# Two buffers for the gate values, the second layer's state on GpSimd, and an earlier column in a graph network kernel

## The diff under test

Four things change. In the second layer's gates (product 3) GpSimd forms the state in four operations, where VectorE did it in three. `z`, `z_off`, `zh` and `h_new` get two buffers each, and `update` no longer waits for the state of the row before, but for that of two rows before; in the plan it no longer waits for `argument`. The double uses of column 0, D1(i, 0) for i from 2 on, move in the list from behind row 1's other uses to the front of row 1. The scheduler's table of durations is changed in two entries and has two more.

```diff
-US = {..., "block": 2.53, ...
-      "update": 0.95, "keep": 0.95, "tanh": 0.5, "state": 0.95, "y3": 0.5, "halves": 1.0, "hop": 0.2, "begin": 9.0}
+US = {..., "block": 2.49, ...
+      "update": 0.95, "keep": 0.95, "tanh": 0.5, "state": 0.95, "result": 2.7, "y3": 0.5, "halves": 1.0, "hop": 0.2, "begin": 9.0, "inputs": 8.0}
...
-        self.dma = 0.0
+        self.dma = US["inputs"]
...
             def update(at):
-                self.gates_free = at if product == 3 else NEVER
+                done.append(at)
+                self.gates_free = max(done) if product == 3 and len(done) == 2 else NEVER
                 self.later(at, "dve", "keep", arg, US["keep"])
 
             def tanh(at):
-                self.later(at, "act", "update", arg, US["update"], update)
-                self.later(at, "act", "tanh", arg, US["tanh"],
-                           lambda at: self.later(at, "dve", "state", arg, US["state"] + 0.45 * (product == 3), state))
-
+                done.append(at)
+                self.gates_free = max(done) if product == 3 and len(done) == 2 else NEVER
+                self.later(at, "act", "tanh", arg, US["tanh"], lambda at: self.later(at, "dve", "state", arg, US["state"], state)
+                           if product == 2 else self.later(at, "pool", "result", arg, US["result"]))
+
+            done = []
             self.gates_free = NEVER
-            self.later(after, "act", "reset", arg, US["reset"],
+            self.later(after - 0.3, "act", "update", arg, US["update"], update)
+            self.later(after - 0.5, "act", "reset", arg, US["reset"],
                        lambda at: self.later(at, "dve", "argument", arg, US["argument"], tanh))
...
         for r in range(NB):
-            todo += [("A1", r, k) for k in range(NB - 1, r - 1, -1)] + [("D1", r, r - 1)] * (r > 0)
-            todo += [("B", r, r)] + [("D1", i, r - 1) for i in range(r + 1, NB) if r]
+            column = [("D1", i, r - 1) for i in range(r + 1, NB) if r]
+            todo += column * (r == 1) + [("A1", r, k) for k in range(NB - 1, r - 1, -1)] + [("D1", r, r - 1)] * (r > 0)
+            todo += [("B", r, r)] + column * (r > 1)
...
-        z = sb("z", [P, B // 2])
-        z_off = sb("z_off", [P, B // 2])
-        zh = sb("zh", [P, B // 2])
+        z = [sb(f"z{i}", [P, B // 2]) for i in range(2)]
+        z_off = [sb(f"z_off{i}", [P, B // 2]) for i in range(2)]
+        zh = [sb(f"zh{i}", [P, B // 2]) for i in range(2)]
         n = [sb(f"n{i}", [P, B // 2]) for i in range(2)]
-        h_new = sb("h_new", [P, B // 2])
+        h_new = [sb(f"h_new{i}", [P, B // 2]) for i in range(2)]
...
             def update(e):
                 layer = GATES[e][0] - 2
                 act.wait_ge(g_reset, e + 1)
-                if e:
-                    act.wait_ge(g_state, e)
-                nc.scalar.activation(z[:, :], ps_z, ACT.Sigmoid, bias=bias[:, layer, 1:2])
-                nc.scalar.activation(z_off[:, :], ps_z, ACT.Sigmoid, bias=bias[:, layer, 2:3], scale=-1.0).then_inc(g_z, 1)
+                if e >= 2:
+                    act.wait_ge(g_state, e - 1)
+                nc.scalar.activation(z[e % 2][:, :], ps_z, ACT.Sigmoid, bias=bias[:, layer, 1:2])
+                nc.scalar.activation(z_off[e % 2][:, :], ps_z, ACT.Sigmoid, bias=bias[:, layer, 2:3], scale=-1.0).then_inc(g_z, 1)
...
+                if e >= 2:
+                    dve.wait_ge(g_state, e - 1)
                 for s, side in enumerate(SIDES):
-                    last = nc.vector.tensor_tensor(packed(zh[side, :]), packed(z[side, :]), piece(old, s), ALU.mult)
-                last.then_inc(g_step, 1)
+                    last = nc.vector.tensor_tensor(packed(zh[e % 2][side, :]), packed(z[e % 2][side, :]), piece(old, s), ALU.mult)
+                last.then_inc(g_keep, 1)
 
             def state(e):
-                product, row = GATES[e]
                 dve.wait_ge(g_n, e + 1)
-                nc.vector.tensor_tensor(n[e % 2][:, :], n[e % 2][:, :], z_off[:, :], ALU.mult).then_inc(g_step, 1)
+                nc.vector.tensor_tensor(n[e % 2][:, :], n[e % 2][:, :], z_off[e % 2][:, :], ALU.mult).then_inc(g_step, 1)
                 dve.wait_ge(g_step, STEPS_TO["state", e])
-                if e and GATES[e - 1][0] == 2:
-                    dve.wait_ge(g_back, FIRST_LAYER[e - 1] + 1)
-                    dve.wait_ge(g_halves, HALVES[GATES[e - 1][1]])
-                last = nc.vector.tensor_tensor(h_new[:, :], n[e % 2][:, :], zh[:, :], ALU.add)
-                if product == 2:
-                    last.then_inc(g_state, 1)
-                else:
-                    last.then_inc(g_step, 1)
-                    dve.wait_ge(g_step, STEPS_TO["state", e] + 1)
-                    x_row = x1[:, row, :, :].rearrange("p k c -> p (k c)")
-                    nc.vector.scalar_tensor_tensor(out=x_row, in0=h_new[:, :], scalar=0.0, in1=x_row,
-                                                   op0=ALU.max, op1=ALU.add).then_inc(g_state, 1)
+                dve.wait_ge(g_keep, KEPT[e])
+                if e >= 2 and GATES[e - 2][0] == 2:
+                    dve.wait_ge(g_back, FIRST_LAYER[e - 2] + 1)
+                    dve.wait_ge(g_halves, HALVES[GATES[e - 2][1]])
+                nc.vector.tensor_tensor(h_new[e % 2][:, :], n[e % 2][:, :], zh[e % 2][:, :], ALU.add).then_inc(g_state, 1)
...
+        @block.gpsimd
+        def _(pool):
+            def result(e):
+                row = GATES[e][1]
+                x_row = x1[:, row, :, :].rearrange("p k c -> p (k c)")
+                mine = RESULTS.index(e)
+                pool.wait_ge(g_n, e + 1)
+                pool.wait_ge(g_z, e + 1)
+                nc.gpsimd.tensor_tensor(n[e % 2][:, :], n[e % 2][:, :], z_off[e % 2][:, :], ALU.mult).then_inc(g_result, 1)
+                pool.wait_ge(g_result, 3 * mine + 1)
+                pool.wait_ge(g_keep, KEPT[e])
+                if e >= 2 and GATES[e - 2][0] == 2:
+                    pool.wait_ge(g_back, FIRST_LAYER[e - 2] + 1)
+                    pool.wait_ge(g_halves, HALVES[GATES[e - 2][1]])
+                nc.gpsimd.tensor_tensor(h_new[e % 2][:, :], n[e % 2][:, :], zh[e % 2][:, :], ALU.add).then_inc(g_result, 1)
+                pool.wait_ge(g_result, 3 * mine + 2)
+                nc.gpsimd.tensor_scalar(h_new[e % 2][:, :], h_new[e % 2][:, :], 0.0, None, ALU.max).then_inc(g_result, 1)
+                pool.wait_ge(g_result, 3 * mine + 3)
+                nc.gpsimd.tensor_tensor(x_row, x_row, h_new[e % 2][:, :], ALU.add).then_inc(g_state, 1)
```

More of the change, by code:

```diff
@@ L20 @@
 FIRST = ((15, 16), (12, 15), (8, 12), (0, 8))
-US = {"double": 3.46, "single": 1.74, "block": 2.53, "landing": 2.2, "project": 0.6, "turn": 0.65, "gates": 1.55,
+US = {"double": 3.46, "single": 1.74, "block": 2.49, "landing": 2.2, "project": 0.6, "turn": 0.65, "gates": 1.55,
       "back": 0.45, "flush": 0.75, "norm": 3.6, "root": 0.5, "h": 0.8, "turned": 1.5, "reset": 0.5, "argument": 0.95,
-      "update": 0.95, "keep": 0.95, "tanh": 0.5, "state": 0.95, "y3": 0.5, "halves": 1.0, "hop": 0.2, "begin": 9.0}
+      "update": 0.95, "keep": 0.95, "tanh": 0.5, "state": 0.95, "result": 2.7, "y3": 0.5, "halves": 1.0, "hop": 0.2, "begin": 9.0, "inputs": 8.0}
 NEVER = 1e9
@@ L38, in __init__ @@
     def __init__(self):
-        self.order = {"pe": [], "dve": [], "act": []}
+        self.order = {"pe": [], "dve": [], "act": [], "pool": []}
         self.uses, self.loads, self.groups, self.gates = [], [], [], []
-        self.free = {"pe": US["begin"], "dve": 0.0, "act": 0.0}
+        self.free = {"pe": US["begin"], "dve": 0.0, "act": 0.0, "pool": 0.0}
         self.bank_free = [0.0] * BANKS
@@ L232, in build @@
     for stage, e in plan.order["dve"]:
-        if stage in ("argument", "keep", "state"):
+        if stage in ("argument", "state"):
             steps += 1
             STEPS_TO[stage, e] = steps
-            steps += stage == "state" and GATES[e][0] == 3
+    KEPT = {e: i + 1 for i, e in enumerate(e for stage, e in plan.order["dve"] if stage == "keep")}
+    RESULTS = [e for stage, e in plan.order["pool"]]
     ctx = ExitStack()
@@ L355, in build @@
         g_n = sem("g_n")
+        g_keep = sem("g_keep")
+        g_result = sem("g_result")
         g_state = sem("g_state")
@@ L442, in halves_of_state @@
                 for s, side in enumerate(SIDES):
-                    last = nc.scalar.activation(piece(part[C:, GATES[e][1], :], s), packed(h_new[side, :]), ACT.Relu)
+                    last = nc.scalar.activation(piece(part[C:, GATES[e][1], :], s), packed(h_new[e % 2][side, :]), ACT.Relu)
                 last.then_inc(g_halves, 1)
@@ L651, in _ @@
                     state(arg)
+        @block.gpsimd
[17 more added lines that the diff above has]
+                nc.gpsimd.tensor_tensor(x_row, x_row, h_new[e % 2][:, :], ALU.add).then_inc(g_state, 1)
+            for stage, arg in plan.order["pool"]:
+                if stage == "result":
+                    result(arg)
         @block.tensor
```

(2 more changed lines are left out.)

## What the kernel has to compute

```python
h = jnp.maximum(_layernorm(x), 0.0)
x = x + (adj @ h) @ weight                      # product 1
h = jnp.maximum(_layernorm(x), 0.0)             # y2
def _ggc(x, adj, W, wih, whh, bih, bhh):
    m = adj @ (x @ W)
    gi = m @ wih.T + bih;  gh = x @ whh.T + bhh
    r = sigmoid(i_r + h_r);  z = sigmoid(i_z + h_z)
    n = tanh(i_n + r * h_n)
    return (1.0 - z) * n + z * x
h = relu(_ggc(h, adj, W1, ...))                 # product 2
return x + relu(_ggc(h, adj, W2, ...))          # product 3
```

## Baseline

| | |
|---|---|
| time, median of 3 runs | 1450.21 us (1449.74 to 1450.26) |
| the profiled execution: time, span | 1449.14 us, 1447.3 us |
| TensorE busy | 1411.5 us (98% of the span) |
| VectorE, ScalarE, GpSimd busy | 520.5 us (36%), 104.3 us (7%), 0.2 us (0%) |
| DMA traffic | 554.25 MB, of it 523 blocks of 1024 KB; 383 GB/s on average |
| the seven 1/40 slices after the first | 421, 421, 421, 422, 420, 422, 404 GB/s |
| L694 (double use), L699 (single use), matmuls | 781.5 us, 573.8 us, x3584 and x2560 |
| chain that ended last | TensorE 93%, DMA 5% |

### One profiled run, no edit

How to read it: one execution, slowest core, us unless ns; L and a number is a source line. 1 busy time by engine, 2 the same in 40 slices (tenths; PEclk the granted TensorE clock), 3 DMA queues, 4 the chain that set the end, 5 groups by cost and what they waited for, 6 DMA issues and landing times.

```text
span 1447.3 us, 16422 instructions
## 1 busy us (share of the span) xinstructions
PE 1411.5 (98%) x6884; PEld 477.5 (33%) x6884; DVE 520.5 (36%) x926; ACT 104.3 (7%) x251; POOL 0.2 (0%) x4
## 2 busy tenths in 40 slices
PE   5889999999999999999999999999999999999997
PEld 1223333333333333333333333333333333333332
DVE  6222121221213222333668633431422405011788
ACT  1000000000000000000022111110000101010133
POOL 0000000000000000000000000000000000000000
PEclk9999999999999999999999999999999999999999
DMA  9999999999999999999899999999999999978993
GB/s 379 421 421 421 422 420 422 404 402 373 422 375 371 414 379 371 380 382 344 292 389 422 421 421 421 399 363 399 383 358 422 359 416 362 412 282 313 413 420 130
DMA packets 78554, 554.25 MB, mean 383 GB/s; under 512 B 8721, under 2 KB 10897, under 8 KB 11409
## 3 DMA queue, kind: packets, MB, share of 16 engines
q1 hardware_dynamic: 78480, 553.20, 95.4%
HBM read 551.07 MB, written 2.10 MB: 382 GB/s over the span
## 4 chain that ended last, share of the span: by engine, by line
PE 93%; DMA 5%; SPq 1%; DVE 0%; issue 0%; ACT 0%; DVEq 0%; ACTq 0%
PE acc L694 53%; PE acc L699 35%; DMA raw<-in_blocks 5%; PE ps L745 1%; PE ps L739 1%; PE ps L741 1%; PE ps L721 1%; PE ps L709 1%; PE ps L751 0%; SPq L378 0%; DVE zh L613 0%; SPq L369 0%; DVE n L619 0%; DVE h_new L624 0%; DVE x L631 0%
## 5 line engine op out<-in xcount | busy, mean ns | idle before, releaser
L694 PE MATMUL acc<-raw,y 128*64 128x512 f32 x3584 | 781.5, 593 | 0.6 <-DMA raw<-in_blocks 0.6
L699 PE MATMUL acc<-raw,y 128*64 128x512 f32 x2560 | 573.8, 597 | 21.4 <-DMA raw<-in_blocks 21.4
L694 PEld LDWEIGHTS acc<-raw,y 128*64 128x64 f32 x3584 | 255.1, 137 | 499.0 <-issue 498.1
L699 PEld LDWEIGHTS acc<-raw,y 128*64 128x64 f32 x2560 | 178.6, 137 | 383.4 <-issue 351.2
L530 DVE TENSOR_TENSOR part<-acc,part 64x512 f32<-64x512 f32 x185 | 126.8, 685 | 257.8 <-PE acc L699 244.0
L531 DVE COPY part<-acc 64x512 f32<-64x512 f32 x19 | 13.0, 684 | 335.5 <-PE acc L694 330.6
L539 DVE TENSOR_TENSOR part<-acc,part 64x512 f32<-64x512 f32 x177 | 122.4, 692 | 6.1
L548 DVE TENSOR_TENSOR part<-acc,part 128x512 f32<-128x512 f32 x91 | 62.9, 692 | 171.6 <-PE acc L694 171.4
L405 ACT ACTIVATE st<-st 128x4 f32<-128x4 f32 x16 | 3.3, 205 | 699.6 <-DVE st L582 699.6
L413 ACT COPY mt<-ps 64x256 f32<-64x256 f32 x32 | 11.7, 367 | 355.6 <-PE ps L721 352.2
L420 ACT ACTIVATE r<-ps,bias 128x256 f32<-128x256 f32 x32 | 15.1, 473 | 134.4 <-PE ps L741 134.4
(11 more groups left out here) (63 smaller groups left out, 272.0 us busy)
## 6 DMA issues: line engine op xcount, KB each, us to landing
raw<-in_blocks SPq DMA_DIRECT2D x523, 1024.0 KB, 10.3
out_x<-x SPq DMA_DIRECT2D x16, 128.0 KB, 8.6
x<-in_x SPq DMA_DIRECT2D x1, 1024.0 KB, 9.0
x<-in_x SPq DMA_DIRECT2D x1, 512.0 KB, 6.9
x<-in_x SPq DMA_DIRECT2D x1, 384.0 KB, 5.3
consts<-in_consts SPq DMA_DIRECT2D x1, 288.0 KB, 3.0
part<-in_staged SPq DMA_DIRECT2D x1, 262.0 KB, 2.8
x<-in_x SPq DMA_DIRECT2D x1, 128.0 KB, 2.1
```

The costliest lines, as they stand in the source:

```text
L694: last = nc.tensor.matmul(bank[side, :], (y13, y2)[half][:, u["k"], kt, :], moving, start=opens and kt == 0, stop=closes and kt == KT - 1)
L699: last = nc.tensor.matmul(bank[side, :], (y13, y2)[half][:, u["k"], kt, :], moving, start=opens and kt < 2, stop=closes and kt >= KT - 2)
```

## Expected

TensorE, busy for 98% of the span, was taken as the bound, so only idle time at head and tail could be won. Gains of 7.5 and 1 us, 8.5 off 1450.2, gave 1441.7 us, between 1437.5 and 1447.5.

## On the chip

About level: a run takes 0.48% less time than it did.

The changed kernel takes 1443.24 us (median of 5 runs, 1442.97 to 1443.59) against 1450.21 us before. The ratio is 0.9952, with a 95% interval of 0.9937 to 0.9967. The profiled execution took 1442.97 us, with a span of 1441.2 us, 6.1 us shorter than before. The medians differ by 7.0 us and the profiled executions by 6.2, because the profiled executions lay 1.1 us (before) and 0.3 us (after) under their medians.

The account below looks back on a forecast made before the run.

Parts of the forecast that it names:

- both terms: The two summed gains: 7.5 us at the head, where blocks arrive too slowly, and 1 us at the tail.
- The forecast gain of the head: Rows 0 to 2: column 0's early double uses leave some 5 of 12.4 us of TensorE's waits, saving 7.5 us.
- The wait that moved to row 2: Singles of rows 1 and 2 after the early column: about 2.3 us of TensorE's wait for blocks stay there.
- the one before the column: Start of row 1, before column 0's double uses: 2.3 us of TensorE's wait for blocks stay.
- The tail: Behind the last block: gates about 2.3 us sooner, GpSimd's four operations 2.7 us, 1.3 more than now; net gain 1 us.
- The reason given for the earlier gates: Last gates wait 3.49 us for the single z_off; two buffers let them start about 2.3 us sooner, after the argument before.
- The feared case: GpSimd's chain outlasts 5.16 us between last gates; some ten rows lose 1 us each, about 1456 us; slower had 0.07.

## Afterwards

### Why the prediction was right in direction, too high in both terms, and wrong on why the last gates start earlier

**The main cause of the gain is the early column.** At the start of the kernel the transfers are slower than TensorE. A block used by one product keeps TensorE for 1.72 us and takes 2.48 us to arrive (1 MB at 422 GB/s). Column 0's blocks, used by two products, keep it for 3.43 us, so that transfers get ahead. Taken ahead of most of row 1's single uses instead of behind them, they moved row 2's projection (the product of its sums with `weight`, which both kernels reach after the same uses) from 176.85 to 171.37 us, and the 5.5 us were still there at the last flush (1434.51 to 1429.03). With this move alone the kernel took 1444.35 us against 1450.03; with everything but this move it took 1448.8, an interval that includes no change.

**The forecast gain of the head, 7.5 us, was mis-sized by its base.** The forecast took all waits for blocks after the first, 12.4 us, as what the column could shorten, and let 5 of them stay. What stays was about right. Between row 0's first flush operation and row 2's projection both kernels execute 31 single uses, 17 double ones and two projections, 31 x 1.72 + 17 x 3.43 + 2 x 0.59 = 112.8 us. The kernel before took 122.9 us for them (53.90 to 176.78), the changed one 116.9 (54.37 to 171.30): 10.1 us of delay became 4.1. Of these 6.0 us 5.5 show at the projection, because row 0 ended 0.5 us later in the changed kernel. The base was wrong in two ways that partly cancel, so that the term came out as near as it did is in part luck. TensorE's waits of the kernel before, cut at the end of row 0 (total us, times, longest us), the first answer up to 53.9 us and the second from there to 180:

```profile
PE acc L699 <- DMA raw<-in_blocks: 15.0, 12, 9.0
...
PE acc L699 <- DMA raw<-in_blocks: 6.4, 12, 0.6
PE acc L694 <- DMA raw<-in_blocks: 0.6, 1, 0.6
```

Of the 12.4 us, 15.0 - 9.0 = 6.0 lie in row 0, which ends before column 0 can start; no order of the column shortens them. And the 7.0 us listed from row 1 on (these 6.4 and the 0.6 of the double uses) understate the delay there, 10.1 us. A block that TensorE waited for shows as 0.55 us of wait and 1.94 us of busy time, 2.49 us together, where an unhindered one takes 1.72: the rest of the delay is shown as busy time.

**The wait that moved to row 2** was foreseen, at 2.3 us, and so was the one before the column, 2.3. Five single uses and a projection between 54.37 and 65.80 need 9.2 us, so 2.2 us of delay lie ahead of the column; the other 1.9 are row 2's. There the transfers set the time again, so the early column's gain ends where transfers have caught up: row 2's projection started between 170.9 and 171.9 us in all four kernels with the early column (the changed one, the move alone, and the changed one with VectorE's state or with one buffer for z), though row 0 ended between 53.5 and 54.4.

**The tail was forecast to gain 1 us and gained 0.6.** The last gates were to start 2.3 us sooner; measured from the last flush they start 2.36 us sooner (5.21 to 2.85 us). GpSimd was to take 2.7 us for the four operations, and took 3.45 (1435.61 to 1439.06), where VectorE takes 1.35 for three. From the last gates to the last operation's end the loss was 1.67 us instead of 1.3. With VectorE forming the state and all else as changed, the last operation ended 7.96 us after the last flush instead of 10.03, and the kernel took 1440.98 us. So moving the state to GpSimd took from the tail 2.1 us of what the rest of the change gave it.

The Trainium skill (GPSIMD Engine Reference, section 3.1, Elementwise) gives a two-input fp32 add on GpSimd 1.96 times VectorE's time, at a larger size. Here the add of n and zh took 726 ns on GpSimd and 425 on VectorE, 1.7 times, so the trace agrees in kind.

**The reason given for the earlier gates did not carry them.** The matmuls of the last row's gates wait for two things of the row before, its z_off and its argument. The forecast credited the second z_off, and took the argument to be ready some 2.3 us sooner. Before the change it was not (start us, us, instruction, idle before it and its releaser):

```profile
1437.94 0.42 DVE L631 SCALAR_TENSOR_TENSOR x<-h_new,x 128x256 f32<-128x256 f32 x1
...
1438.74 0.47 ACT L427 ACTIVATE z<-ps,bias 128x256 f32<-128x256 f32 x1 [2.59 <-DVE x L631]
1438.92 0.42 DVE L601 TENSOR_TENSOR n<-n,ps 128x256 f32<-128x256 f32 x1
```

In VectorE's program the argument (n, L601) stood behind the state of a yet earlier row (x, L631). It ended at 1439.34, only 0.38 us before the gates started, so a second z_off with VectorE's order as it was could have won 0.4 us at most. After the change no state stands between the last flush and the argument:

```profile
1431.20 0.42 DVE L609 TENSOR_TENSOR n<-n,ps 128x256 f32<-128x256 f32 x1
```

It now ends 2.59 us after the start of the last flush instead of 4.83, and it is what the gates wait for last. With one buffer for z and its complement and the state on GpSimd the argument ends 2.60 us after the flush and the gates start 2.86 us after it, just as early; with two buffers and the state on VectorE it is 2.59 and 2.85. So neither GpSimd nor the second z is needed for the early gates by itself. What these kernels share is the new plan, in which z is formed before the argument, and the two buffers of zh and of the new state. The state on VectorE with one buffer for z in that plan wasn't tried (with two, the state of the row before was done 1.7 us before z began, which speaks for one being enough), nor the plan with all the old buffers, so which part suffices alone stays open. The second buffer of z earns its place behind the gates: without it the last z waited 2.25 us and the last operation ended 1.5 us later.

**The feared case, GpSimd holding back the rows,** did not come: from the first's start to the last's end its four operations take 3.4 to 3.6 us, two rows share about 10 us, and no matmul waited for GpSimd.

### What to carry to other kernels

Where transfers are slower than the compute at the start, use those blocks first that keep the engine longest per byte, and count the gain only up to the next point at which transfers set the time again. Cut a sum of waits at the point where the change can first act, and compare elapsed time with the time of the same work unhindered, since a starved matmul's delay is partly shown as busy time. Where an engine waits for two operands, see when the second of them came before the first is credited: here it came 0.38 us before the engine started, and the 2.4 us were won by VectorE's order. An engine that is free in the average is no gain for the last link of a chain: there the operation's own time counts, and GpSimd's was 2.1 us too long.

### What the runs showed of the hardware

A GpSimd operation can slow a VectorE operation beside it. The product z h on VectorE (part of the tile's answer: duration in ns, min/median/max) in the changed kernel:

```profile
L623 DVE TENSOR_TENSOR zh<-z,part x32: 421/422/865, 1361.1 to 1435.1; 64x256 f32<-64x256 f32 x32
```

and with the state on VectorE:

```profile
L623 DVE TENSOR_TENSOR zh<-z,part x32: 420/422/423, 1361.7 to 1435.8; 64x256 f32<-64x256 f32 x32
```

In the last row the pair took 1.29 us instead of 0.86, while GpSimd's last operation of the row before ran (1434.91 to 1435.65). The Trainium skill (SBUF — State Buffer, "Who interferes with whom") says that a VectorE instruction with two SBUF inputs contends with a GpSimd instruction that reads SBUF; these rows agree.

On GpSimd the one-input maximum against a constant took no less than a two-input add:

```profile
L669 POOL TENSOR_TENSOR h_new<-n,zh x16: 722/726/733, 1362.6 to 1436.6; 128x256 f32<-128x256 f32 x16
...
L671 POOL TENSOR_SCALAR h_new<-h_new x16: 845/845/846, 1363.4 to 1437.4; 128x256 f32<-128x256 f32 x16
```

VectorE does maximum and addition to x in one operation of 0.43 us; here they take two, 845 and 734 ns (median).
